# Rotary embedding's turned copy from one product instead of two, and weighted sums in a ring of three work banks

**Trace summary.** How to read it: one execution, slowest core, us unless ns; L and a number is a source line. 1 busy time by engine, 2 the same in 40 slices (tenths; PEclk the granted TensorE clock), 3 DMA queues, 4 the chain that set the end, 5 groups by cost and what they waited for, 6 DMA issues and landing times.

```text
span 684.8 us, 11184 instructions
## 1 busy us (share of the span) xinstructions
PE 592.8 (87%) x3778; PEld 302.8 (44%) x3778; DVE 481.9 (70%) x1879; ACT 328.9 (48%) x474; POOL 167.8 (25%) x328
## 2 busy tenths in 40 slices
PE   3354577678998989989899989999999989999997
PEld 1121342144445444644445444554446435644553
DVE  3579835677698779976798769987898679531321
ACT  1101133438634864267533863458534862497442
POOL 4010022235302430133302430054204420233200
PEclk9865566599999999999999999999999999999999
DMA  6451140002500350005300170005400340000000
GB/s 214 123 137 47 53 122 1 1 7 63 154 1 6 101 147 1 1 7 154 92 2 7 37 198 13 1 6 155 94 0 7 111 121 1 7 17 1 1 15 15
DMA packets 29744, 38.45 MB, mean 56 GB/s; under 512 B 3412, under 2 KB 25048, under 8 KB 29400
## 3 DMA queue, kind: packets, MB, share of 16 engines
q1 hardware_dynamic: 29688, 37.74, 19.8%
HBM read 22.66 MB, written 15.60 MB: 56 GB/s over the span
## 4 chain that ended last, share of the span: by engine, by line
PE 43%; DVE 6%; issue 2%; ACT 2%; DVEq 0%; ACTq 0%
PE accum_y L780 12%; PE accum L766 5%; PE work L611 3%; PE score L743 3%; PE work L598 3%; PE score L754 3%; PE work L613 3%; PE work L603 3%; PE work L612 3%; DVE junk L929 2%; PE work L620 2%; PE work L658 1%; ACT pT L505 1%; PE accum_y L778 1%; PE work L641 1%
## 5 line engine op out<-in xcount | busy, mean ns | idle before, releaser
L929 DVE CUSTOM_DVE_ANT_0 junk<-score,mask_q 128x384 bf16<-128x384 f32 (+3 forms) x512 | 216.8, 486 | 42.2 <-PE score L743 41.3
L505 ACT ACTIVATE pT<-score 128x1024 f32<-128x1024 f32 (+1 forms) x192 | 160.9, 881 | 62.2 <-PE score L754 61.1
L456 POOL TENSOR_SCALAR_AFFINE_SELECT pT<-pT 128x256 f32<-128x256 f32 x256 | 103.5, 425 | 260.5 <-ACT pT L505 259.8
L573 ACT ACTIVATE hid<-work,b 128x512 f32<-128x512 f32 x128 | 88.0, 689 | 129.9 <-PE work L613 128.5
L780 PE MATMUL accum_y<-hid,w 128*128 128x512 f32 x256 | 136.5, 616 | 0.1
L743 PE MATMUL score<-ks,qs 64*128 64x384 bf16 (+3 forms) x512 | 61.5, 327 | 28.6 <-DVE row_max L929 14.6
L611 PE MATMUL work<-xe,w 128*128 128x512 f32 x128 | 80.9, 632 | 0.3 <-DVE res L1016 0.2
L766 PE MATMUL accum<-pT,v 128*32 128x512 f32 (+3 forms) x1024 | 80.7, 459 | 0.0
L754 PE MATMUL score<-qs,ks 64*128 64x512 bf16 (+3 forms) x512 | 60.2, 308 | 13.6 <-ACT pT L505 8.3
L446 POOL TENSOR_TENSOR powout<-powin,half_pow 128x4 f32<-128x4 f32 (+1 forms) x24 | 29.5, 1228 | 137.5 <-DVE powin L875 92.4
L743 PEld LDWEIGHTS score<-ks,qs 64*128 64x128 bf16 x512 | 18.7, 96 | 81.5 <-issue 36.1
(11 more groups left out here) (145 smaller groups left out, 727.3 us busy)
## 6 DMA issues: line engine op xcount, KB each, us to landing
qs<-q_stack_d SPq DMA_DIRECT2D x32, 256.0 KB, 4.4
ks<-k_stack_d SPq DMA_DIRECT2D x32, 256.0 KB, 5.2
q_stack_d<-parts SPq DMA_DIRECT2D x8, 384.0 KB, 2.6
k_stack_d<-parts SPq DMA_DIRECT2D x8, 384.0 KB, 2.8
q_stack_d<-parts SPq DMA_DIRECT2D x8, 256.0 KB, 2.9
k_stack_d<-parts SPq DMA_DIRECT2D x8, 256.0 KB, 3.1
x_item<-in_x SPq DMA_DIRECT2D x4, 256.0 KB, 7.4
w<-in_W2T SPq DMA_DIRECT2D x1, 1024.0 KB
```

The source lines that it names most:

```text
L456: ins = pool.affine_select(out=tile, in_=tile, compare_op=ALU.is_ge, fill=0.0, base=0, pattern=[[0, 2], [1, P]], channel_multiplier=-1)
L505: nc.scalar.activation(pT[:, g % 2, half:half + 2, first:last], SC[i][:, :, 0:last - first], ACT.Exp, scale=SCALE).then_inc(sc_free[i].sem, 1)
L573: nc.scalar.activation(hid[:, c % 4, :], W[i][:, :], ACT.Relu, bias=b1[:, c:c + 1])\
L929: ins = V_.tensor_tensor_reduce(junk[:, i, spare:spare + cols], SC[i][:, j, to:to + cols], mask_q[:, T - cols:T], 1.0, -3e38, ALU.add, ALU ...
```

**Timings so far.**

| | us |
|---|---|
| median of 3 runs | 690.87 (690.38 to 694.11) |
| profiled execution, its own time | 686.81 |
| its span in the trace | 684.8 |
| TensorE matmul busy | 592.8 (87%) |
| VectorE busy | 481.9 (70%) |
| ScalarE busy | 328.9 (48%) |
| GpSimd busy | 167.8 (25%) |

**Task.**

```python
def apply_rope(x):                       # x: heads, tokens, 8
    half = d // 2
    ang = pos * inv_freq[None, :]
    sin, cos = (jnp.sin(ang), jnp.cos(ang))
    x1, x2 = (x[..., :half], x[..., half:])
    return jnp.concatenate([x1 * cos - x2 * sin, x1 * sin + x2 * cos], axis=-1)

def mla_attention(x, Wq, Wdkv, Wuk, Wuv, Wo, ln_g, ln_b):
    q = (x @ Wq.T).reshape(b, t, N_HEADS, HEAD_DIM).transpose(0, 2, 1, 3)
    latent = layernorm(x @ Wdkv.T, ln_g, ln_b)
    k = (latent @ Wuk.T).reshape(...).transpose(0, 2, 1, 3)
    v = (latent @ Wuv.T).reshape(...).transpose(0, 2, 1, 3)
    q, k = apply_rope(q), apply_rope(k)
    scores = jnp.einsum('bhqd,bhkd->bhqk', q, k) / np.sqrt(HEAD_DIM)
    attn = jax.nn.softmax(jnp.where(causal, scores, -jnp.inf), axis=-1)
    out = jnp.einsum('bhqk,bhkd->bhqd', attn, v).transpose(0, 2, 1, 3).reshape(b, t, D_MODEL)
    return out @ Wo.T
```

**Modification.** QR and KR go away. VectorE reads the bank of Q (or K) three times: times cos in all 128 partitions, and times sin in two halves of 64 partitions, each written into the other half of rope_b; the lower half of the sine table is negated once at the start. The accum bank becomes the third bank of the work ring, and each weighted sum is a work stage SUM like the others, read out by ScalarE. The two setup products also go through the ring. MERGE is a new string.

```diff
-FRONT = ("moments", "norm", "T_N", "LATENT", "zn", "Q", "QR", "split_q", "T_Z", "K", "KR", "split_k")
+FRONT = ("moments", "norm", "T_N", "LATENT", "zn", "Q", "split_q", "T_Z", "K", "split_k")
...
-        names = [x for g in range(NG) for x in (("sum", g), ("out", g), f"T_OUT{g}")]
+        names = [x for g in range(NG) for x in (f"SUM{g}", f"T_OUT{g}")]
...
 MERGE = """
-ff0ffffffffffffffmmffmsmmfmmmmmfmffmmmmmmmmmmfmf1sssssssmmpsmsspmmspsmsmsmmpspmssmpssmmssmsmsmmpsmpm
-mmpppmpfccssffssfcsssffsscfsscffpccpssffsspscfpseeseecsseesfspceemspemmeeemmppmmeecsspemmpmmeeemmemp
...
+ff0fffffffffsfffmmmmmmmmmmmmmmmmmmmmmmffff1ssfsssssssssfpsspfsssspsssmmpssmmmmmmmsmmpsmmmpmmpmpmmmmc
+cfmscffffcssssscsffscspccssfessfeepsspesscfeessecsspmememmeesmsesmemmpmmepecsemmpmmeempsmmemmemmceec
...
-def by_turns(kinds):
+def by_turns(kinds, banks):
...
-    return {event: (i % 2, i // 2 + 1) for i, event in enumerate(taken)}
+    return {event: (i % banks, i // banks + 1) for i, event in enumerate(taken)}
...
-WORK_AT = by_turns(("work",))
-SCORE_AT = by_turns(("score", "max"))
+WORK_AT = by_turns(("work",), 3)
+SCORE_AT = by_turns(("score", "max"), 2)
...
-        W = [ctx.enter_context(nc.psum_tensor(f"work{i}", [P, 512], F32)) for i in range(2)]
-        A = [ctx.enter_context(nc.psum_tensor(name, [P, 512], F32)) for name in ("accum", "accum_y")]
+        W = [ctx.enter_context(nc.psum_tensor(f"work{i}", [P, 512], F32)) for i in range(3)]
+        accum_y = ctx.enter_context(nc.psum_tensor("accum_y", [P, 512], F32))
...
                 if unit % 6 == 0 and (item or g > 1):
-                    act.wait_ge(*sum_full.at(item, g - 1))
+                    act.wait_ge(*(filled(item, f"SUM{g - 2}") if g > 1 else filled(item - 1, f"SUM{g + 2}")))
...
-                elif what == "out":
-                    act.wait_ge(*sum_full.at(item, k + 1))
-                    if k >= 2 or item:
-                        act.wait_ge(*filled(*((item, f"T_OUT{k - 2}") if k >= 2 else (item - 1, f"T_OUT{k + 2}"))))
-                    nc.scalar.activation(oT_raw[:, k % 2, :], A[0][:, :], ACT.Copy).then_inc(sum_free.sem, 1)
...
+                elif k.startswith("SUM"):
+                    g = int(k[3:])
+                    if g >= 2 or item:
+                        act.wait_ge(*(filled(item, f"T_OUT{g - 2}") if g >= 2 else filled(item - 1, f"T_OUT{g + 2}")))
+                    copy(item, k, oT_raw[:, g % 2, :], whole)
...
+            def weighted_sum(g):
+                def emit(bank):
+                    for i, (kt, (at, q0)) in enumerate(KT_AT.items()):
+                        for j in range(4):
+                            last = pe.matmul(bank[32 * j:32 * j + 32, q0:T], v[:, kt, 4 * g + j, :],
+                                             pT[:, g % 2, j, at:at + T - q0], start=(i == 0), stop=(i == NT - 1))
+                    return last
+                return emit
...
-                if name in ("Q", "QR"):
-                    return product(wq[:, ("Q", "QR").index(name), :], nT[:, :])
+                if name == "Q":
+                    return product(wq[:, :], nT[:, :])
...
+                V_.tensor_scalar(sin[P // 2:, :], sin[P // 2:, :], -1.0, None, ALU.mult)
...
-                for m in (wq, wk):
-                    V_.tensor_scalar(m[:, 1, 0:P // 2], m[:, 0, P // 2:P], -1.0, None, ALU.mult)
-                    last = V_.tensor_copy(m[:, 1, P // 2:P], m[:, 0, 0:P // 2])
...
-                if name in "QK":
-                    V_.tensor_tensor(rope_a[:, :], W[i][:, :], cos[:, :], ALU.mult).then_inc(w_free[i].sem, 1)
-                    return
-                V_.tensor_tensor(rope_b[:, :], W[i][:, :], sin[:, :], ALU.mult).then_inc(w_free[i].sem, 1)
-                dve.wait_ge(*read_out(item, name[0]))
+                V_.tensor_tensor(rope_a[:, :], W[i][:, :], cos[:, :], ALU.mult)
+                for half in range(2):
+                    h0, h1 = 64 * half, 64 - 64 * half
+                    ins = V_.tensor_tensor(rope_b[h1:h1 + 64, :], W[i][h0:h0 + 64, :], sin[h0:h0 + 64, :], ALU.mult)
+                ins.then_inc(w_free[i].sem, 1)
                 dve.wait_ge(*read_out(item, name))
                 V_.tensor_tensor(rope_a[:, :], rope_a[:, :], rope_b[:, :], ALU.add).then_inc(qk_ready[s].sem, 1)
```

More of the change, by code:

```diff
@@ L117 @@
 MERGE = """
-ff0ffffffffffffffmmffmsmmfmmmmmfmffmmmmmmmmmmfmf1sssssssmmpsmsspmmspsmsmsmmpspmssmpssmmssmsmsmmpsmpm
-mmpppmpfccssffssfcsssffsscfsscffpccpssffsspscfpseeseecsseesfspceemspemmeeemmppmmeecsspemmpmmeeemmemp
[L120 to L127, removed]
+ff0fffffffffsfffmmmmmmmmmmmmmmmmmmmmmmffff1ssfsssssssssfpsspfsssspsssmmpssmmmmmmmsmmpsmmmpmmpmpmmmmc
+cfmscffffcssssscsffscspccssfessfeepsspesscfeessecsspmememmeesmsesmemmpmmepecsemmpmmeempsmmemmemmceec
+meeeeffeeccfssesffsseesffcecesspessccfsseeffsseeppsepcfsfseessceffmmeemefmmpssfffmfsffpmsfemmfeemfce
+semmfemmpmmfpmmeeecmmeeemeefmceefeefscfssffesseceesscffespsscccfsspesffseepffsseesscecesseffmspfsmee
+sfmefmmpmmeemememcsffsfmmeeffffpmmefmmpmmpfmmmeefceecfmeeeeefseccffsseessfscssffeeecsspccssefessffee
+spspseessffeccsseffemmeemfffssfpsmfffsfmmpmmpeemmpmmeepmfmfeemceemmemfcmmfeeeemmfceeeeesccffsscffssf
+sesseeccssffeepcssefpsseffssfpeeefsseepssccsefmmfpmmffffsseemsffffmmeeemmffeepmmeemceesmemmpmmeempem
+mmcfffmesceeeeeffssccffssesscssfccessfecessefpssefesspfpcsseesseessecpsseemmpmmeepmmpmmeemepmmeecemm
+ceemcemmeeemmeecemmceeeemmcceecceeseeessceesseesseesseecsseesspssepsesspssepsseeespsseeppepeccececee
+eececceecceeeeeceeeeeeeceeeeeceeeeeeeeeeeeeeeeeeee
 """
@@ L132, in schedule @@
     rest = {name: iter([e for item in range(N_ITEM) for e in events_of(name, item)]) for name in STREAMS}
-    setup = {"0": ("setup", 0, 0), "1": ("setup", 1, 0)}
+    setup = {"0": ("work", "LATENT_W", 0), "1": ("work", "OWN", 0)}
     out = [setup[x] if x in setup else next(rest[x]) for x in "".join(MERGE.split())]
@@ L169, in program @@
         nmax_d = nc.dram_tensor("nmax_d", [3 * NH, T], BF16, kind="Internal").ap()
-        wq = sb("wq", [P, 2, P])
+        wq = sb("wq", [P, P])
         wdkv = sb("wdkv", [P, LAT])
@@ L175, in program @@
         lat_affine = sb("lat_affine", [LAT, P])
-        wk = sb("wk", [P, 2, P])
+        wk = sb("wk", [P, P])
         wv = sb("wv", [P, P])
@@ L265, in program @@
         late_loads = sem("late_loads")
-        setup_pe = sem("setup_pe")
         setup_dve = sem("setup_dve")
@@ L288, in program @@
         sc_free = [signal(f"sc_free{i}") for i in range(2)]
[L289 to L292, removed]
+        w_full = [signal(f"w_full{i}") for i in range(3)]
+        w_free = [signal(f"w_free{i}") for i in range(3)]
         y_full = signal("y_full")
@@ L343, in _ @@
                              (wdkv[:, :], w["WdkvT"]), (wukv_raw[:, 0:P], w["WukT"]), (wukv_raw[:, P:], w["WuvT"]),
-                             (wq[:, 0, :], w["WqT"]), (cos[:, :], w["cos"]), (sin[:, :], w["sin"])):
+                             (wq[:, :], w["WqT"]), (cos[:, :], w["cos"]), (sin[:, :], w["sin"])):
                 sp.dma_start(dst, src).then_inc(loads, 16)
@@ L532, in _ @@
                     act.wait_ge(*y_full.at(item, 1))
-                    nc.scalar.activation(yT[:, :], A[1][:, :], ACT.Identity, bias=idle_neg[:, 0:1]).then_inc(y_free.sem, 1)
+                    act.wait_ge(*read_out(0, "OWN"))
+                    nc.scalar.activation(yT[:, :], accum_y[:, :], ACT.Identity, bias=idle_neg[:, 0:1]).then_inc(y_free.sem, 1)
                 elif what == "esim":
@@ L548, in _ @@
                     if item:
-                        act.wait_ge(*sum_full.at(item, 0))
+                        act.wait_ge(*filled(item - 1, f"SUM{NG - 1}"))
                     else:
@@ L578, in _, with setup_latent, setup_experts @@
         def _(pe):
[L579 to L587, removed]
+            def setup_latent(bank):
+                return pe.matmul(bank[:, 0:2 * P], lat_affine[:, :], wukv_raw[:, :], start=True, stop=True)
+            def setup_experts(bank):
                 for c in range(NCH):
-                    pe.matmul(A[1][:, 0:1], w2[:, c, :], relu_b1[:, c:c + 1], start=(c == 0), stop=(c == NCH - 1))
+                    pe.matmul(bank[:, 0:1], w2[:, c, :], relu_b1[:, c:c + 1], start=(c == 0), stop=(c == NCH - 1))
                 for c in range(NCH):
-                    last = pe.matmul(A[0][0:NE, 0:D], relu_b1_by_e[:, c, :], w2[:, c, :],
+                    last = pe.matmul(bank[0:NE, P:P + D], relu_b1_by_e[:, c, :], w2[:, c, :],
                                      start=(c == 0), stop=(c == NCH - 1))
-                last.then_inc(setup_pe, 1)
+                return last
             def transposes(src, rows=P):
@@ L661, in attend @@
                 return emit
-            def stage(item, name):
+            def weighted_sum(g):
[4 more added lines that the diff above has]
+                                             pT[:, g % 2, j, at:at + T - q0], start=(i == 0), stop=(i == NT - 1))
+                    return last
+                return emit
```

(61 more changed lines are left out.)

**Outcome.** Faster: a run takes 1.3% less time than it did.

| | before | after |
|---|---|---|
| median | 691.94 us (690.38 to 694.11, 4 runs) | 682.80 us (678.86 to 684.51, 4 runs) |
| ratio | | 0.9871, 95% interval 0.9831 to 0.9910 |
| span of the profiled execution | 684.8 us | 680.8 us |

The account below looks back on a forecast made before the run. TensorE was taken to bound the kernel from 200 us on. 690.9 - 14.2 (products) + 3 (VectorE's rope) - 3 (ring and merge) was given as about 676.5 us, in 8 of 10 cases between 667 and 687.

Parts of the forecast that it names:

- The removed products: QR and KR on TensorE: twelve products at two records of 0.592 us save 14.2 us, nearly all of it showing.
- the first two items: Four of the 16 removed products lie at their front, where TensorE has idle time anyway; counted for little.
- I take back 3 us: VectorE's rope: one sine multiply becomes two, 11 us more work over the run, of which 3 us lengthen the time.
- the stacked operands are made well ahead of the scores: Reason for the small VectorE price: its added work lies between Q or K and stack transfers made well ahead.
- The gain of 3 us for order and ring: Third work bank lets TensorE run a stage further ahead; with the new merge, 3 us gained from 5 to 6% idle.
- The clock, the strongest way to the other side: New merge leaves early gaps, TensorE stays at 0.68 clock: 18 us more, about 695 us; slower by over 0.5%: 0.06.
- 64 partitions take as long as 128: VectorE's sine multiply: each of the two 64-partition multiplies taken at the same 0.69 us, since the row length stays.

**Why the prediction was nearly right.**

The prediction was 676.5 us and a gain; measured were 682.8 us, 1.3% less than before. The main cause of the gain is that TensorE, which sets the pace from the third item on, has 16 products fewer: issuing them again in the changed kernel costs 13.7 us (682.8 to 696.5), with one sine multiply in place of two 12.9 us (677.6 to 690.5), and 11.1 us in the old order of stages (696.5 to 707.5).

("Old order" is the string of stages before, "new order" the one of the change; the new-order kernels have the ring of three banks, the old-order ones two unless it is said.)

- **The removed products, forecast at 14.2 us, have the right size.** The sum was twelve products at two records of 0.592 us. The two records of a product overlap, and one product takes 1.10 us in the timeline of the kernel after, which makes 13.2; four records back to back were 1.98 us before, 0.99 a product. That the first two items, with four of the 16 products, count little held in the old order: item 1's row maxima are split at 146.2 us with the products and 146.4 without. In the new order it did not: 150.5 against 147.1 and 147.6 against 144.2 us, in one profiled execution of each. So of the 13.7 us some 3.4 belong there, and part of the good fit is luck.

```profile
458.93 1.10 PE L596 MATMUL work<-znT,wk 128*128 128x512 f32 x2
```

- **The step that failed is "I take back 3 us" for VectorE's longer rope.** In the new order the second sine multiply costs 6.0 us with the products kept (696.5 against 690.5, ratios 1.0081 and 0.9983, whose intervals do not overlap) and 5.3 us by the medians without them (682.8 against 677.6, where they do overlap). So roughly half of the 11 us that VectorE gained in work shows in the time, not a quarter. The prediction gave the reason that the stacked operands are made well ahead of the scores, and reasoned from the stretch after 200 us. About half of the price lies before it: up to item 1's row maxima the multiply costs 2.9 us in both pairs of profiled executions, all that four multiplies of 0.69 us last, where VectorE is the fuller engine (busy 10.00 us between 50 and 60 us, TensorE 4.82). From there to item 6's it costs 3.7 and 3.0 us, near the 3 us of the prediction.

```profile
50.00:60.00 10.00, 4.82 (x26) 0.95 (x26) 10.00 (x51) 0.00 (x0) 0.00 (x0) 1.00 0.01 2
```

- **The price depends on what stands behind the rope, and the prediction did not look there.** It counted the added multiply, but the change also makes one piece of a rope that stood in two, with other work of VectorE between them. In the old order the two together cost 16.4 us (707.5 against 691.1), more than the products save: with the rope changed and nothing else the kernel takes 696.5 us and is 0.84% slower than before. There TensorE waits 2.57 us in one place for the experts' input, which VectorE now makes behind the whole rope and made inside it before, and 1.23 us in another for the bank of Q, which stays taken until VectorE has read it three times. How the 16.4 us divide into the added multiply and the one piece was not tested.

- **The gain of 3 us for order and ring was mis-stated.** With the work of the kernel before, but the rope in one piece, they bring nothing that can be told from none (690.5 us, ratio 0.9983, interval 0.9947 to 1.0019). With the new rope they are worth 11.1 us (707.5 to 696.5), and with the products removed as well 13.7 (696.5 to 682.8); nearly all of that is the order, since rope and ring in the old order take 695.0 us. So the change needs its new order to be a gain at all. Whether the order alone gains something and the one piece takes it away again stays open: no kernel has the new order with the rope in two pieces.

- **The terms against the miss of 6.3 us.** The products were 0.5 us less than forecast, the sine multiply 2.3 to 3.0 more, order and ring (with the one piece) 2.3 less, and the median before was 691.9 in place of 690.9. That adds up to 6.1 to 6.8 us. It is no independent check, since the kernel after is an end of two of these differences. Two slips are in the prediction's arithmetic: its sum gives 676.7, not 676.5, and 2.8 us on top of 77.9 and 84.8 are 80.7 and 87.6, not 82 to 91; measured were 85.2 and 88.3.

- **The clock, the strongest way to the other side, did not come as it was put.** The way was that TensorE stays at a mean clock of 0.68 up to 200 us, which would cost 18 us. Over the first 200 us it was 0.92 in the kernel after and 0.79 before, and 180 to 200 us ran at 1.00. With one sine multiply it was 0.79, and that execution was among the shortest of all (674.5 us), so a lower clock early does not by itself make the kernel long. But later in the profiled execution of the kernel after, some 13.6 us (between 520 and 535 us) ran at half clock, behind a stretch in which TensorE was busy 3.84 of 5 us and had waited 2.17 us for VectorE's norm2. If all its work there took twice the time, that cost at most some 7 us of that execution; this is an estimate and was not tested. The same wait stands in the three other kernels in the new order, with 10.2 us (one sine multiply), 10.3 us (one sine multiply and all products) and 3.5 us (products twice) at half clock; the kernel before was busy 3.05 of 5 us at 550 us and kept its clock. In the old order with the new rope and the products removed the mean clock is 0.97 over 200 to 600 us; with the products back it is 1.00 and 0.97 in its two halves. The TensorE page of the Trainium skill ("TensorE: Matmul & The Clock Gate", section "What's actually happening") says that the throttled state is the default and activity releases it. The fall behind the gap agrees with that; that TensorE was busy 5.00 of 5 us in two windows, 525 to 535 us, and stayed at half clock does not bear it out. How much of the median this makes isn't settled, since no kernel was run that closes that gap alone.

```profile
550.00:555.00 5.00, 3.05 (x26) 1.25 (x30) 1.93 (x7) 3.60 (x6) 2.30 (x6) 1.00 0.96 220
555.00:560.00 5.00, 4.94 (x53) 2.13 (x45) 4.48 (x21) 2.25 (x4) 0.48 (x2) 1.00 0.44 99
```

(These two lines are of the kernel before.)

- That 64 partitions take as long as 128 was assumed, and the trace has it: 689 and 690 ns. The Trainium skill's page "VectorE: DVE Perf Modes" (section "Why `tensor_reduce` can't reduce along partition axis") calls each of the 128 partition lanes an independent pipeline without a path between lanes. The duration agrees with the first half of this. The multiply that reads partitions 0 to 63 and writes 64 to 127 does bring values to other partitions, so the second half doesn't hold for every instruction.

Open stays how the 12 us between old and new order divide over single places. The waits of 2.57 and 1.23 us behind one rope were seen in the old order and not in the new (TensorE waits at most 0.6 us for a rope there), and neither was moved by itself.

**What to carry to other kernels.**

Work taken off the engine that is full paid close to its whole duration here. What another engine gets for it had a price that depended on where it stood: 16 multiplies of 0.69 us, 11 us, cost about 6 us in one order, half of it in the first two items, where that engine was the full one. In another order they cost 16 us together with the rope in one piece and a bank held for it. Before counting on slack of an engine that is 80% busy, look for what waits for it right behind the place where the work goes in, look at the stretches where that engine is the full one, and time the trade and the order apart. Each without the other would have been called useless here: +0.84% for the trade in the old order, -0.17% for the new order with the old work.

**What the runs showed of the hardware.**

VectorE multiplies 64 partitions and writes them into the other 64 in 689 ns; a straight multiply of 128 partitions takes 690. Two matmul records of one fp32 product of 512 columns are 0.592 us each at full clock and overlap: one product took 1.10 us, two back to back 1.98, so a sum over records is 8 to 20% too high. At half clock one product took 2.08 us (529.74 us in the kernel after). TensorE's clock fell to half behind 5 us in which it was busy 3.84, with 5.00 of 5 just before; behind the same gap of 2.2 us in four kernels it stayed there for 13.6, 10.3, 10.2 and 3.5 us, and the kernel before kept its full clock behind 5 us with 3.05 busy. So the length of the gap alone did not tell what the clock would do.
